# Causal attention moved into the first layer's block, started by token tile; context parts on GpSimd; signs as 32-bit numbers

## The chip, the cores and the metric

The kernel runs on all 8 cores of one Trainium2 chip: 4 sequences, two cores to each. A core holds all 256 tokens of its sequence (two tiles of 128) as far as it needs them, and owns 64 tokens of each tile from the second attention on. Nothing passes between cores. The metric is the device time in microseconds of the slowest core, the median of several executions.

## The reference, cut to what matters

Six blocks follow each other, each with a residual and a layernorm. The change is in the fourth block and at its two ends:

```
x = LN(x + L0_attn(x))                  # 32 heads of 8, decayed causal
x = LN(x + L0_graph(ctx, x))            # similarity graph, top 76 of 256
x = LN(x + L0_ffn(x))                   # ternary weights, Hadamard-rotated 8-bit activations
x = LN(x + L1_attn(x))                  # K_lat = x Wkc', V_lat = x Wvc'; K = K_lat Wku', V = V_lat Wvu';
                                        # Q = x WQ' + bQ; causal softmax over 16 heads of 16; out WO' + bO
x = LN(x + L1_xattn(x, ctx, ctx))       # 32 query heads of 8, 8 key heads, no mask
x = LN(x + L1_experts(x))               # 8 experts, top 2
```

The ternary weights are `clip(round(w / mean|w|), -1, 1) * mean|w|`; the kernel gets them from a sign (ScalarE) and a comparison with half the mean (VectorE).

## The kernel before

Three functions, `layer0`, `causal` and `cross_and_experts`, each open a block of their own, in which every engine has a hand-written order of instructions and waits on named semaphores. At the end of a block all engines meet; no instruction of the next block runs before that.

**End of `layer0` (the FFN).** The two token tiles go through the FFN one behind the other. For the hidden layer of 1024, VectorE and GpSimd do three butterfly steps (L776, L781, L881, L1017), TensorE turns the sums (L542), rotates them (L551, L552, L559), turns the rounded values (L571, `turn_hidden_rounded`) and multiplies by the down weights (L582, `down`). `keep_clock` issues matmuls of zeros (L495). VectorE makes the ternary weights (L964, L971) from 16-bit signs of ScalarE (L686, L690), which lie over `QM` and `QK`; it takes the maxima (L1029, L1034), adds the residual (L1056), and after a root on GpSimd (L157, L158) writes the normalised tile `M.X` (L164). GpSimd's last work ahead of the roots is L881 and the tile for the residual (L859).

**`causal`.** TensorE transposes both tiles of `M.X` (L1145), picks the core's own 128 columns with matmuls against a constant (L1149), and makes the latents (L1155), the queries of all four head groups (L1160), keys (L1165) and values (L1168); ScalarE and VectorE bring them to SBUF (L1268, L1270, L1274, L1279, L1326, L1328, L1338). The softmax is done in two passes over two pairs of head groups. `first_pass` puts the mask (L1174) and the scores (L1179) into four banks, VectorE takes the maxima (L1345), TensorE turns them (`turn_maxima`, L1194), VectorE adds them to the queries (L1353), and `second_pass` (L1203, L1210) makes the scores again, transposed and less their maxima. ScalarE takes exponentials (L1284), `weigh` multiplies by the values (L1223), and the sums are turned, normalised and turned back (L1357, L1231, L1362, L1363, L1236, L1290). The output product goes to bank 4 (L1253, L1263) on top of the core's own rows of `M.X` (L1247); VectorE adds the bias (L1378), and the layernorm ends the block with `M.XO` and `M.XP`.

In the same block the context is made ready for the next one: VectorE splits it into three bfloat16 parts in `M.CS` (`split`, L176 to L182), TensorE turns them into bank 6 (L1258), ScalarE copies them to `M.KX` (L1301); GpSimd clears `M.CS`, `M.QS`, `M.KX`, `M.VX` and this block's buffers (L1306 to L1318).

**`cross_and_experts`** starts with VectorE's split of the queries (L180) and ends with the output DMA.

## Time and profile before

| what | value |
|---|---|
| runs | 143.98, 144.02 and 152.3 us; median 144.02 |
| profiled execution, slowest core | 144.28 us |
| its span, cores 0 to 7 | 138.7, 142.6, 142.0, 141.4, 138.7, 142.0, 142.6, 140.7 us |
| what lies around the span | 1.68 us |
| busy, core 1 | TensorE 114.5, VectorE 91.7, ScalarE 68.1, GpSimd 43.2 us |
| granted TensorE clock, mean | 0.943 to 0.959 |

Spans go from a core's first to its last instruction. Times on the page are those of core 1. A granted clock of 1.00 is 2.4 GHz, 0.50 is 1.2 GHz. Matmuls overlap, so that the busy time of a group is start to end of a run of them; fp32 matmuls that aren't transposes show as two records each.

### The profile page before, as it was taken

The numbers are of one execution on the slowest core, as the hardware profiler recorded it, in microseconds if no ns is written. First come the engines' busy times: TensorE is split into PE (matmuls) and PEld (weight loads), VectorE is DVE, ScalarE is ACT, GpSimd is POOL, SyncE is SP. The second block draws the span as 40 slices with busy tenths as digits, with TensorE's granted clock in tenths as the row PEclk, the third lists the DMA queues.
The fourth block names the chain that finished last, engine by engine and source line by source line (L and its number), as shares of the span: only waits on it lengthen the run. The fifth ranks groups of instructions, "written<-read, shape, count | busy, mean of one in ns | idle before, by whom it ended". The sixth has DMA issues, their size and how long they took to land. (4 is left out here: it accounts for less than half of the span.)

```text
span 142.6 us, 2623 instructions; the slowest of 8 cores (138.7 to 142.6 us)
## 1 busy us (share of the span) xinstructions
PE 114.5 (80%) x990; PEld 72.4 (51%) x990; DVE 91.7 (64%) x246; ACT 68.1 (48%) x111; POOL 43.2 (30%) x81
## 2 busy tenths in 40 slices
PE   6999989997759789964699979840979977899960
PEld 2454354684514379842687546620745433544640
DVE  0038999987778999998272591347797651526631
ACT  3068899997574436663114006260436675032310
POOL 6046897224847347003770000003000000150002
PEclk9999999999999999999659999999569999999996
DMA  3999999899300000000000000000000000000001
GB/s 90 222 303 321 297 347 307 255 362 308 131 0 0 0 7 0 0 0 0 0 7 0 0 0 5 0 5 0 0 0 0 5 0 0 0 5 0 0 0 37
DMA packets 3180, 10.74 MB, mean 75 GB/s; under 512 B 608, under 2 KB 1120, under 8 KB 2528
## 3 DMA queue, kind: packets, MB, share of 16 engines
q1 hardware_dynamic: 3168, 10.57, 23.8%
q8 instruction: 8, 0.13, 0.4%
q14 instruction: 4, 0.03, 0.1%
HBM read 10.44 MB, written 0.13 MB: 74 GB/s over the span
## 5 line engine op out<-in xcount | busy, mean ns | idle before, releaser
L157 POOL TENSOR_SCALAR RS<-AG 128x1 f32<-128x1 f32 x7 | 3.7, 527 | 75.8 <-DVE AG L147 75.8
L664 ACT ACTIVATE PR<-PS,NEAR 128x1024 f32<-128x1024 f32 x12 | 12.9, 1122 | 0.9 <-PE PS L401 0.9
L1634 DVE TENSOR_REDUCE x_NM<-PS 128x4 f32<-128x1024 f32 x8 | 9.7, 1222 | 2.9 <-PE PS L1453 2.7
L1577 ACT ACTIVATE x_PR<-PS 128x512 f32<-128x512 f32 x16 | 8.6, 597 | 2.3 <-PE PS L1466 2.0
L825 POOL TENSOR_SCALAR_AFFINE_SELECT PR<-PR 128x1024 f32<-128x1024 f32 x8 | 8.6, 1096 | 0.6 <-ACT PR L664 0.6
L1444 PE MATMUL PS<-IDB,QS 128*128 128x128 bf16 x32 | 4.1, 278 | 5.2 <-DVE QS L178 5.2
L401 PE MATMUL PS<-QM,QK 32*128 32x512 f32 x48 | 6.8, 639 | 1.3 <-ACT PR L664 1.2
L1284 ACT ACTIVATE c_PR<-PS 128x768 f32<-128x768 f32 x4 | 3.0, 808 | 8.7 <-PE PS L1210 8.7
L1544 PE MATMUL PS<-GU,x_XT 128*128 128x512 f32 x16 | 7.1, 597 | 0.0
L1453 PE MATMUL PS<-KX,x_Q 128*128 128x256 bf16 x32 | 6.6, 346 | 0.3 <-ACT x_Q L1569 0.3
L928 DVE MAX8 M<-TK 128x8 f32<-128x256 f32 x18 | 6.7, 412 | 0.0
L1466 PE MATMUL PS<-x_Q,KX 128*128 128x512 bf16 x16 | 5.1, 383 | 1.8 <-ACT x_Q L1585 0.7
L421 PE MATMUL PS<-PR,VM 128*32 128x128 f32 x192 | 6.5, 276 | 0.0
L421 PEld LDWEIGHTS PS<-PR,VM 128*32 128x32 f32 x192 | 4.9, 110 | 3.1 <-issue 1.6
L932 DVE MATCH_REPLACE8 TK<-M,TK 128x256 f32<-128x256 f32 x16 | 6.4, 408 | 0.0
L1444 PEld LDWEIGHTS PS<-IDB,QS 128*128 128x128 bf16 x32 | 3.2, 128 | 6.1 <-DVE QS L178 5.6
L900 DVE TENSOR_SCALAR QM<-QK,NEAR 128x512 f32<-128x512 f32 x2 | 1.3, 700 | 7.6 <-ACT QK L634 7.6
L495 PE MATMUL PS<-WARM 128*128 128x512 bf16 x21 | 6.0, 379 | 0.0
L1345 DVE TENSOR_REDUCE c_NMX<-PS 128x4 f32<-128x1024 f32 x4 | 4.7, 1219 | 1.5 <-PE PS L1179 1.5
L359 PE MATMUL PS<-WARM 128*128 128x512 bf16 x10 | 4.4, 631 | 1.2 <-DVE WARM L896 1.2
L1569 ACT COPY x_Q<-PS 128x512 bf16<-128x512 bf16 x4 | 2.2, 588 | 6.4 <-PE PS L1444 6.4
L1475 PE MATMUL PS<-x_PR,VX 128*32 128x128 f32 x128 | 5.2, 279 | 0.1
(278 smaller groups left out, 291.2 us busy)
## 6 DMA issues: line engine op xcount, KB each, us to landing
GU<-in_GU SPq DMA_DIRECT2D x1, 2048.0 KB, 15.7
RAW<-in_gate SPq DMA_DIRECT2D x1, 1024.0 KB, 9.6
RAW<-in_up SPq DMA_DIRECT2D x1, 1024.0 KB, 12.7
RAW<-in_down SPq DMA_DIRECT2D x1, 1024.0 KB, 15.9
DN<-in_DN SPq DMA_DIRECT2D x1, 1024.0 KB, 17.4
...
```

The source lines that it names most:

```text
L401: nc.tensor.matmul(bank(M, 2 * (s % 3) + g % 2), KT[rows, o, kt * P:(kt + 1) * P], QM[rows, :, o, qt * P:(qt + 1) * P], start=True, stop=T ...
L421: last = nc.tensor.matmul(bank(M, 6 + qt)[32 * i:32 * i + 32, chunk * P:(chunk + 1) * P], VM[:, kt, V_AT[m] + chunk, i, :], PR[:, s, g % 2 ...
L495: nc.tensor.matmul(bank(M, at), M.WARM[:, 0:P], M.WARM[:, :], start=True, stop=True)
L664: nc.scalar.activation(PR[:, s, :, :, :].rearrange("p g i q -> p (g i q)"), bank(M, 2 * (s % 3), 2), ACT.Exp, bias=bias, scale=0.125).then ...
L825: nc.gpsimd.affine_select(out=v, in_=v, compare_op=ALU.is_ge, fill=0.0, base=0, pattern=[[0, 2 * I0], [1, P]], channel_multiplier=-1).then ...
L928: done[i] = t.inc(nc.vector.max(M8[:, i, :], TK[:, i, :] if k else SIM[:, i, :]))
L932: done[i] = t.inc(nc.vector.match_replace(TK[:, i, :], M8[:, i, :], TK[:, i, :] if k else SIM[:, i, :], LOWEST))
L1444: last = nc.tensor.transpose(bank(M, at).bitcast(BF16)[:, g * P:(g + 1) * P], pair, M.IDB[:, :])
L1453: last = nc.tensor.matmul(out[:, (g % 2) * S:(g % 2 + 1) * S], Q1[:, j, g, :], KX[:, half, j, :], start=True, stop=True)
L1544: last = nc.tensor.matmul(bank(M, EXPERTS + b), XT[:, c, :], M.GU[:, b, c, :], start=c == 0, stop=c == CH - 1)
L1577: nc.scalar.activation(PR[n % 3][:, kt, :, :].rearrange("p g q -> p (g q)"), bank(M, score_bank(n) + kt), ACT.Exp, scale=DX ** -0.5).then_ ...
L1634: nc.vector.tensor_reduce(NM[:, n // 2 * 2 * GX + n % 2:(n // 2 + 1) * 2 * GX:2], bank(M, 2 * (n % 2), 2).rearrange("p (g k) -> p g k", g=GX),
```

## The change

`causal` becomes a class, `Causal`, whose engine parts are called at the end of the streams of `layer0` (now `layer0_and_causal`), so that the two share one block. Its buffers lie over buffers of `layer0`. The parts by name:

- `tensor`: three mask products and four zero matmuls, then per token tile the turn (a product with a permutation that puts the core's own 64 tokens first), latents and keys; queries of the first pair of head groups, with their bias as a one-row product; `first_pass(0)`; the rest of the keys, values and queries; the other masks; and then the order shown at the end of it. `turn_maxima`, `second_pass`, `weigh`, `turn_sums` and `turn_back` are as before.
- Own rows of `M.X` are picked into bank 6, and VectorE adds the bias to them ahead of the maxima.
- The context's split goes from VectorE to GpSimd (`context_parts`), ahead of `normalised(1)`; TensorE turns it (`turn_context`) in place of three of four zero matmuls in the FFN; ScalarE's `KX` copies stand ahead of its attention work.
- The clearing of `M.VX`, `M.CS`, `M.QS`, `M.KX` goes to GpSimd's start.
- ScalarE's signs are written as float32, over `VM`, `QM` and the first two hidden tiles.
- `M.XO` is written behind `M.XP`. The constants have 1098 columns instead of 1290.

```diff
-C_SEL = C_KB + 1
-C_OWN = C_SEL + HALF
-C_MKQ = C_OWN + TPS * P
+C_PERM = C_KB + 1
+C_MKQ = C_PERM + P
...
-        M.BQ = sb("BQ", [P, HA // G0])
+        M.BQ = sb("BQ", [1, 2 * D])
...
-        layer0(M)
-        causal(M)
+        layer0_and_causal(M)
...
-        over_pair = QM[:, :, :, :].rearrange("p i o t -> p (i o t)").bitcast(BF16)
-        OVER = [over_pair[:, 0:2048], over_pair[:, 2048:4096], QK[:, :, :, :].rearrange("p k o t -> p (k o t)").bitcast(BF16)]
+        OVER = [VM[:, :, :, :, :].rearrange("p k u i w -> p (k u i w)"), QM[:, :, :, :].rearrange("p i o t -> p (i o t)"), early_steps[:, 0:2 * FF]]
...
+        floats = early_steps[:, 0:3 * FF]
+        attention = Causal(M, ONE=ONE, VM=FIRST[:, :], NMX=W["k"], XT=W["v"], LAT=QG, QT=W["g"], KT=RAW[0][:, 0:FF], PR=floats,
+                           CN=RAW[0][:, FF:FF + HF], NT=RAW[0][:, FF + HF:FF + HF + D], OT=RAW[0][:, FF + HF + D:2 * FF],
+                           Y=RAW[1][:, 0:D], OWN=RAW[1][:, D:2 * D], RD=RAW[1][:, 2 * D:2 * D + 4 * G0])
...
-            keep_clock(4, 3)
+            attention.turn_context(pe)
+            keep_clock(1, 3)
             turn_hidden_rounded(1)
             down(0)
             down(1)
+            attention.tensor(pe)
...
             act.preload_act_table(ACT.Exp)
+            attention.scalar(act)
...
+            nc.gpsimd.memset(M.VX[:, :, :, :].rearrange("p k h w -> p (k h w)"), 0.0)
+            nc.gpsimd.memset(M.CS[:, :, :, :, :].rearrange("p k h s d -> p (k h s d)").bitcast(F32), 0.0)
+            nc.gpsimd.memset(M.QS[:, :, :, :].rearrange("p h s d -> p (h s d)").bitcast(F32), 0.0)
+            nc.gpsimd.memset(M.KX[:, :, :, :].rearrange("p h j t -> p (h j t)").bitcast(F32), 0.0).then_inc(made, 1)
+            pool.wait_ge(made, 5)
+            for m in range(THIRD):
+                nc.gpsimd.memset(M.VX[:, :, m::THIRD, THIRD * DX + m], 1.0)
+            nc.gpsimd.memset(M.CS[:, :, :, len(K_SLOTS), 0:3].rearrange("p k h d -> p (k h) d"), 1.0).then_inc(made, 1)
...
             last_difference(1)
+            attention.context_parts(pool)
             normalised(1)
             for a in range(TPS):
                 norm_root(M, pool, t, [a], M.stats, 2 * TPS + a + 1, M.rooted)
+            attention.gpsimd(pool)
...
-                norm_apply(M, dve, Z[a], M.X[:, a:a + 1, :], [a], M.rooted, 2 * TPS + a + 1)
+                norm_apply(M, dve, Z[a], M.X[:, a:a + 1, :], [a], M.rooted, 2 * TPS + a + 1).then_inc(attention.x_ready, 1)
...
+            attention.vector(dve)
...
+    def turn_context(self, pe):
+        M, nc = self.M, self.M.nc
+        pe.wait_ge(self.cs, 1)
+        for j in range(KV // 2):
+            for kt in range(TPS):
+                last = nc.tensor.transpose(bank(M, 2).bitcast(BF16)[:, (j * TPS + kt) * P:(j * TPS + kt + 1) * P],
+                                           M.CS[:, kt, 2 * j:2 * j + 2, :, :].rearrange("p h s d -> p (h s d)"), M.IDB[:, :])
+        last.then_inc(self.cT, 1)
...
+        def first_mask(at):
+            nc.tensor.matmul(bank(M, at), M.IDB[:, :], mask, start=True, stop=False)
+        def turn_tokens(i):
+            pe.wait_ge(self.x_ready, i + 1)
             for c in range(CH):
+                last = nc.tensor.matmul(bank(M, 7)[:, c * P:(c + 1) * P], M.X[:, i, c * P:(c + 1) * P], perm, start=True, stop=True)
+            last.then_inc(self.xT, 1)
+        def own_rows(i):
+            nc.tensor.matmul(bank(M, 6)[HALF * i:HALF * i + HALF, 0:D], M.CST[:, C_PERM:C_PERM + HALF], M.X[:, i, :],
+                             start=True, stop=True).then_inc(self.own, 1)
+        def latents(i):
+            pe.wait_ge(self.xT_sb, i + 1)
             for c in range(CH):
+                last = nc.tensor.matmul(bank(M, 7)[:, D + i * P:D + (i + 1) * P], M.WCT[:, c, :], XT[:, c, i * P:(i + 1) * P],
+                                        start=c == 0, stop=c == CH - 1)
+            last.then_inc(self.lat, 1)
+        def biases(pair):
+            for n in (2 * pair, 2 * pair + 1):
+                nc.tensor.matmul(bank(M, 4)[:, n * P:(n + 1) * P], M.BQ[0:1, n * P:(n + 1) * P], self.ONE[0:1, :], start=n % 2 == 0, stop=False)
+        def queries(pair):
+            for n in (2 * pair, 2 * pair + 1):
                 for c in range(CH):
+                    own = XT[:, c, :].rearrange("p (i t) -> p i t", i=TPS)[:, :, 0:HALF]
+                    last = nc.tensor.matmul(bank(M, 4)[:, n * P:(n + 1) * P], M.WQ[:, c, n * P:(n + 1) * P], own,
+                                            start=False, stop=n % 2 == 1 and c == CH - 1)
+            last.then_inc(self.q_ps, 1)
+        def keys(n, at, first, cols):
+            return nc.tensor.matmul(bank(M, at)[:, first:first + cols.stop - cols.start], M.WUT[0:DC, n * P:(n + 1) * P], LAT[0:DC, cols],
+                                    start=True, stop=True)
+        for r in (0, 1, 3):
+            first_mask(r)
+        keep_clock(4)
+        turn_tokens(0)
+        own_rows(0)
+        pe.wait_ge(M.late_loaded, 16 * 8)
+        latents(0)
+        first_mask(2)
+        biases(0)
+        pe.wait_ge(self.lat_sb, 1)
+        turn_tokens(1)
+        for n in range(2):
+            last = keys(n, 5, n * S, slice(0, P))
+        last.then_inc(self.k_ps, 1)
+        latents(1)
+        queries(0)
+        pe.wait_ge(self.lat_sb, 2)
+        pe.wait_ge(self.k_sb0, 1)
+        for n in range(2):
+            last = keys(n, 5, n * S + P, slice(P, S))
+        last.then_inc(self.k_ps, 1)
+        own_rows(1)
+        def first_pass(pair):
+            for k in range(2):
+                n = 2 * pair + k
                 for r in range(G0):
+                    rows = slice(HEAD * r, HEAD * r + HEAD)
+                    last = nc.tensor.matmul(bank(M, 4 * pair + r)[:, k * S:(k + 1) * S], QT[rows, n, :], KT[rows, n, :],
+                                            start=False, stop=k == 1)
+                    if k:
+                        last.then_inc(self.score[r], 1)
+        pe.wait_ge(self.q_sb0, 1)
+        pe.wait_ge(self.k_sb1, 1)
+        first_pass(0)
+        pe.wait_ge(self.own_sb, 1)
+        for n in range(2):
+            keys(2 + n, 7, n * S, slice(0, S)).then_inc(self.k_ps, 1)
+            nc.tensor.matmul(bank(M, 6)[:, n * D:(n + 1) * D], LAT[DC:P, n * P:(n + 1) * P], M.WUT[DC:P, 0:D],
+                             start=True, stop=True).then_inc(self.v_ps, 1)
+        biases(1)
+        queries(1)
+        first_mask(5)
+        pe.wait_ge(self.k_sb1, 2)
+        first_mask(7)
+        pe.wait_ge(self.v_sb, TPS)
+        first_mask(6)
+        pe.wait_ge(self.q_sb1, 1)
+        first_mask(4)
...
+        turn_maxima(0)
+        first_pass(1)
+        second_pass(0)
+        turn_maxima(1)
+        second_pass(1)
+        pe.wait_ge(self.made, 1)
+        weigh(0)
+        turn_sums(0)
+        turn_back(0)
+        weigh(1)
+        turn_sums(1)
+        pe.wait_ge(self.o_sb, 1)
+        pe.wait_ge(self.ex, 3)
+        nc.tensor.matmul(bank(M, 4)[:, 0:D], self.OT[:, 0, :], M.WO[:, 0, :], start=True, stop=False)
+        turn_back(1)
+        pe.wait_ge(self.o_sb, 2)
+        nc.tensor.matmul(bank(M, 4)[:, 0:D], self.OT[:, 1, :], M.WO[:, 1, :], start=False, stop=True).then_inc(self.y_ps, 1)
...
+    def scalar(self, act):
+        M, nc = self.M, self.M.nc
+        one = M.CST[:, C_KB:C_KB + 1]
+        act.wait_ge(self.cT, 1)
+        for half in range(2):
+            rows = slice(DC * half, DC * half + DC)
+            nc.scalar.copy(M.KX[rows, half, :, :].rearrange("p j t -> p (j t)"), bank(M, 2).bitcast(BF16)[rows, :])
+        def turned(i):
+            act.wait_ge(self.xT, i + 1)
+            nc.scalar.copy(self.XT[:, :, i * P:(i + 1) * P], bank(M, 7)[:, 0:D].rearrange("p (c t) -> p c t", c=CH)).then_inc(self.xT_sb, 1)
+        def latents(i):
+            act.wait_ge(self.lat, i + 1)
+            nc.scalar.copy(self.LAT[:, i * P:(i + 1) * P], bank(M, 7)[:, D + i * P:D + (i + 1) * P]).then_inc(self.lat_sb, 1)
+        turned(0)
+        latents(0)
+        turned(1)
+        latents(1)
+        act.wait_ge(self.k_ps, 2)
+        nc.scalar.activation(self.KT[:, 0:2, P:S], bank(M, 5).rearrange("p (n k) -> p n k", k=S)[:, :, P:S], ACT.Identity,
+                             bias=one).then_inc(self.k_sb1, 1)
+        act.wait_ge(self.k_ps, 4)
+        nc.scalar.activation(self.KT[:, 2:4, :].rearrange("p n k -> p (n k)"), bank(M, 7), ACT.Identity, bias=one).then_inc(self.k_sb1, 1)
+        act.wait_ge(self.v_ps, TPS)
+        act.wait_ge(self.made, 1)
+        for kt in range(TPS):
+            nc.scalar.copy(self.VM[:, kt, :, 0:DA], bank(M, 6)[:, kt * D:(kt + 1) * D].rearrange("p (h d) -> p h d", d=DA)).then_inc(self.v_sb, 1)
+        act.wait_ge(self.q_ps, 2)
+        nc.scalar.copy(self.QT[:, 2:4, :].rearrange("p n q -> p (n q)"), bank(M, 4)[:, 2 * P:4 * P]).then_inc(self.q_sb1, 1)
...
+    def context_parts(self, pool):
+        M, nc = self.M, self.M.nc
+        t = M.pool_links
+        pool.wait_ge(M.late_loaded, 16 * 8)
+        src = M.CTX[:, :, :].rearrange("p k (h d) -> p (k h) d", d=DX)
+        rest = M.CR[:, :, :]
+        def slot(s):
+            return M.CS[:, :, :, s, :].rearrange("p k h d -> p (k h) d")
+        link(pool, t, nc.gpsimd.tensor_copy(slot(0), src))
+        nc.gpsimd.tensor_copy(slot(3), slot(0))
+        nc.gpsimd.tensor_copy(slot(5), slot(0))
+        link(pool, t, nc.gpsimd.tensor_tensor(rest, src, slot(0), ALU.subtract))
+        link(pool, t, nc.gpsimd.tensor_copy(slot(1), rest))
+        nc.gpsimd.tensor_copy(slot(4), slot(1))
+        link(pool, t, nc.gpsimd.tensor_tensor(rest, rest, slot(1), ALU.subtract))
+        nc.gpsimd.tensor_copy(slot(2), rest).then_inc(self.cs, 1)
+    def gpsimd(self, pool):
+        M, nc = self.M, self.M.nc
+        t = M.pool_links
+        link(pool, t, nc.gpsimd.memset(self.VM[:, :, :, :].rearrange("p k h w -> p (k h w)"), 0.0))
+        nc.gpsimd.memset(self.VM[:, :, :, DA], 1.0).then_inc(self.made, 1)
+        nc.gpsimd.memset(self.NMX[:, :, :, :].rearrange("p n r w -> p (n r w)"), 0.0).then_inc(self.made, 1)
+        for m in range(THIRD):
+            nc.gpsimd.tensor_copy(M.VX[:, :, m::THIRD, DX * m:DX * m + DX],
+                                  M.CTX[:, :, :].rearrange("p k (h d) -> p k h d", d=DX)[:, :, m::THIRD, :])
+        norm_root(M, pool, t, [0], M.stats, NORMS_BEFORE + 1, M.rooted)
+    def vector(self, dve):
+        M, nc = self.M, self.M.nc
+        t = M.dve_links
+        NMX, QT = self.NMX, self.QT
+        dve.wait_ge(self.k_ps, 1)
+        nc.vector.tensor_scalar(self.KT[:, 0:2, 0:P], bank(M, 5).rearrange("p (n k) -> p n k", k=S)[:, :, 0:P],
+                                M.CST[:, C_KB:C_KB + 1], None, ALU.add).then_inc(self.k_sb0, 1)
+        dve.wait_ge(self.q_ps, 1)
+        nc.vector.tensor_copy(QT[:, 0:2, :].rearrange("p n q -> p (n q)"), bank(M, 4)[:, 0:2 * P]).then_inc(self.q_sb0, 1)
+        dve.wait_ge(self.own, TPS)
+        nc.vector.tensor_tensor(self.OWN, bank(M, 6)[:, 0:D], M.WOB[:, :], ALU.add).then_inc(self.own_sb, 1)
+        dve.wait_ge(self.made, 2)
...
+        maxima(0, 0)
+        maxima(0, 1)
+        with_maxima(0)
+        maxima(1, 0)
+        maxima(1, 1)
+        with_maxima(1)
+        take_sums(0)
+        normalise(0)
+        take_sums(1)
+        normalise(1)
+        Y = self.Y
+        dve.wait_ge(self.y_ps, 1)
+        dve.wait_ge(self.own_sb, 1)
+        link(dve, t, nc.vector.tensor_tensor(Y[:, 0, :], bank(M, 4)[:, 0:D], self.OWN, ALU.add))
+        norm_stats(M, dve, t, Y, [0], M.stats)
+        dve.wait_ge(M.rooted, NORMS_BEFORE + 1)
+        xp = M.XP[:, :, :].rearrange("p (j g k) d -> p j g k d", g=GX, k=2)
+        y = Y[:, 0, :].rearrange("p (j k g d) -> p j k g d", k=2, g=GX, d=DX)
+        for k in range(2):
+            nc.vector.tensor_scalar(xp[:, :, :, k, :], y[:, :, k, :, :], M.AG[:, 0, 0:1], M.RS[:, 0:1],
+                                    ALU.subtract, ALU.mult)
+        nc.vector.tensor_scalar(M.XO[:, 0, :], Y[:, 0, :], M.AG[:, 0, 0:1], M.RS[:, 0:1], ALU.subtract, ALU.mult)
```

## Rows read from the trace of the kernel before

**Rows 1.** Timeline of core 1 (start, duration, engine, line, operation), layernorm to first scores

```profile
68.91 0.41 DVE L164 TENSOR_SCALAR X<-PR,AG,RS 128x256 f32<-128x256 f32 x1
70.09 0.41 DVE L164 TENSOR_SCALAR X<-PR,AG,RS 128x256 f32<-128x256 f32 x1 [0.77 <-POOL RS L158]
71.26 0.37 ACT L1268 COPY c_XT<-PS 128x256 f32<-128x256 f32 x1 [4.11 <-PE PS L1145]
72.45 2.02 PE L1155 MATMUL PS<-c_XT,WCT 128*128 128x256 f32 x4
79.67 1.15 PE L1179 MATMUL PS<-c_KT,c_QT 32*128 32x256 f32 x16
```

**Rows 2.** The same view, core 6

```profile
68.24 0.41 DVE L164 TENSOR_SCALAR X<-PR,AG,RS 128x256 f32<-128x256 f32 x1 [0.77 <-POOL RS L158]
94.64 0.42 DVE L1378 TENSOR_TENSOR c_Y<-PS,WOB 128x256 f32<-128x256 f32 x1 [1.52 <-PE PS L1263]
```

**Rows 3.** Windows of core 1 (busy by engine, granted clock, DMA share, GB/s)

```profile
68.00:70.00 2.00, 0.00 (x0) 0.00 (x0) 1.25 (x4) 0.00 (x0) 1.65 (x4) 1.00 0.00 0
72.00:75.00 3.00, 3.00 (x12) 2.64 (x12) 2.23 (x7) 0.37 (x1) 2.94 (x6) 0.50 0.01 3
```

**Rows 4.** Windows of core 6

```profile
69.00:75.00 6.00, 6.00 (x25) 5.64 (x26) 3.05 (x11) 0.75 (x2) 4.94 (x13) 0.50 0.02 4
```

**Rows 5.** Timeline of core 1, first scores to the residual

```profile
80.97 3.49 DVE L1345 TENSOR_REDUCE c_NMX<-PS 128x4 f32<-128x1024 f32 x3 [1.54 <-PE PS L1179]
83.39 0.44 PE L1194 MATMUL PS<-NEAR,c_NMX 128*128 128x128 f32 x2 [0.53 <-DVE c_NMX L1345]
87.38 1.12 PE L1210 MATMUL PS<-c_QT,c_KT 32*128 32x128 f32 x32
95.03 0.42 DVE L1378 TENSOR_TENSOR c_Y<-PS,WOB 128x256 f32<-128x256 f32 x1 [1.52 <-PE PS L1263]
98.35 0.23 DVE L180 CAST QS<-XP 128x128 bf16<-128x128 f32 x1 [0.30 <-PEq L1116]
```

**Rows 6.** Timeline of core 1, prices on TensorE at the full clock

```profile
59.11 2.05 PE L559 MATMUL PS<-CST,PR 128*128 128x128 f32 x16 [0.24 <-ACT PR L710]
62.30 1.03 PE L495 MATMUL PS<-WARM 128*128 128x512 bf16 x4
```

**Rows 7.** Timeline of core 1, VectorE and GpSimd beside each other in the FFN

```profile
55.92 0.93 DVE L1017 TENSOR_TENSOR PR<-PR 128x256 f32<-128x256 f32 x1
56.55 1.94 POOL L859 TENSOR_SCALAR X<-Y,AG,RS 128x256 f32<-128x256 f32 x1
56.77 0.68 DVE L781 TENSOR_TENSOR PR<-PR 128x512 f32<-128x512 f32 x1
59.90 1.28 DVE L971 SCALAR_TENSOR_TENSOR TDT<-RAW,HALVES,QK 128x1024 bf16<-128x1024 f32 x1
63.73 0.78 ACT L715 ACTIVATE PR<-PS,CST,f_SC 128x512 f32<-128x512 f32 x1 [1.07 <-DVE f_SC L1037]
```

**Rows 8.** Timeline of core 1, GpSimd alone, and beside a VectorE product

```profile
25.95 0.29 POOL L837 CAST IDB<-NEAR 128x128 bf16<-128x128 f32 x1
33.01 1.27 POOL L157 TENSOR_SCALAR RS<-AG 128x1 f32<-128x1 f32 x1 [6.13 <-DVE AG L147]
68.00 0.23 POOL L157 TENSOR_SCALAR RS<-AG 128x1 f32<-128x1 f32 x1 [9.51 <-DVE AG L147]
```

**Rows 9.** Timeline of core 1, ScalarE

```profile
65.87 1.28 ACT L766 ACT_TABLE_LOAD   x1
94.13 2.03 ACT L1301 COPY KX<-PS 64x1024 bf16<-64x1024 bf16 x2
```

**Rows 10.** Timeline of core 1, GpSimd at the start, and its longest clearing

```profile
10.73 1.76 POOL L806 TENSOR_SCALAR QM<-QK,NEAR 128x512 f32<-128x512 f32 x1 [7.58 <-ACT QK L634]
73.67 1.02 POOL L1311 MEMSET KX<- 128x1024 f32 x1
```

**Rows 11.** Timeline of core 0, start of the last block

```profile
95.00 0.23 DVE L180 CAST QS<-XP 128x128 bf16<-128x128 f32 x1 [0.30 <-PEq L1116]
```

368 lines of the change are left out of this document (117 added, 251 removed).

## Prediction

> **What bounds the kernel now.** I read the time by core first (the table of the profile), then the chain of waits, then the timeline of the slowest core around the causal stage, then windows with the granted clock. The chain alternates between engines; no engine is the bound of the whole. So a change is worth what it takes from the handing over in its stage. In the causal stage the reader is to see three stretches on core 1. From the second normalised tile (ready at 70.09 + 0.41 = 70.50 us) to the first scores (79.67) it takes 9.2 us [rows 1]. From there to the second pass of the second pair (87.38) it takes 7.7 us, and VectorE's maxima run nearly without a gap in it [rows 5]. From there to the add at L1378 (95.03) it takes 7.65 us [rows 5].
>
> The first stretch holds a price that isn't in the work: TensorE did nothing from 68 to 70 us, and then ran at a granted 0.50, the 1.2 GHz level, from 72 to 75 us [rows 3]. Core 6, equally long, had its tile 1.85 us earlier (68.65), but worked at 0.50 through 69 to 75 us [rows 4], and needed 26.0 us to its L1378 where core 1 needed 24.5 [rows 1, 2]. The slowest core now is either late or long at the low clock.
>
> **The change, part by part.** All times are core 1's of the profiled execution. At the full clock a record of an fp32 product of 128 columns costs 0.11 (16 in 2.05, less the last one's way out of about 0.15), a product has two records, so 0.22; one of 256 columns costs 0.44. A bfloat16 product of 512 columns costs 0.22 (4 in 1.03) [rows 6]. ScalarE's copy of 256 columns is 0.37 and VectorE's operation on 256 is 0.42 [rows 1, 5].
>
> *The clock.* Seven products, three masks and four of zeros, 7 x 0.22 = 1.5 us, follow `down(1)` and end at about 69.2, with the first tile ready at 68.91 + 0.41 = 69.32 [rows 1]. From there TensorE has work nearly without a break, so I sum with full-clock prices. With the old front at the full clock, L1155 would cost about 1.0 instead of 2.02 [rows 1]. In the trace TensorE kept 1.00 while it was idle from 68 to 70, and it fell after that [rows 3]; this idle time is what goes.
>
> *Front.* Turn of tile 0 at 69.36 (two products and the way out, 0.6), copy 0.37, to 70.35. Then on TensorE: latents 0.44 + 0.15 (result at 71.0), mask 0.22, bias products 0.44, free at 71.5. The second tile, ready at 70.50, therefore waits 1 us for TensorE. Its turn ends at 72.1, the copy at 72.5, latents(1) are issued until 72.95, queries(0), four products, until 73.85, the late keys until 74.3 and out at 74.45, ScalarE's copy until 74.85. Scores start at 74.9 instead of 79.67: 4.8 earlier. VectorE's copies of keys and queries (0.42 each) lie beside this. So do the own rows (2 x 0.44 on TensorE, the second in the 0.5 us before the scores). The barrier at the end of `layer0`, 70.50 to 70.82, is part of the 4.8.
>
> *Middle.* VectorE's first maxima start 1.30 after the scores, as now (80.97 less 79.67), so at 76.2, and two take until 78.6 (three took 3.49) [rows 5]. Meanwhile TensorE has to issue: scores 1.0, keys and values of two groups 0.9 (they share the rows of the array), bias 0.44, queries 0.88, four masks 0.88. That ends at 79.1, behind ScalarE's copies of keys, values and queries, which end at 78.8. So turning the maxima starts at 79.1, not 78.6, and `first_pass(1)` stands behind it: 79.35. VectorE gets the second pair's maxima at 80.65 and ends them at 83.0. VectorE is thus idle for 1.6 us (80.65 less 78.6 less one add of 0.42) where now it has maxima to take; this is the part of the gain that is given back. Turn 0.44, add 0.42, and the handing over seen before L1210 bring `second_pass(1)` to 84.3 instead of 87.38: 3.1 earlier.
>
> *End.* The rest is 7.65 now; the own rows leave it, but `weigh(1)` now stands behind `turn_back(0)`, which has to wait for VectorE's normalising, so that it starts no earlier against the pass than before. I take 0.1 off for the context's turn. L1378's place is reached at 91.85 instead of 95.03: 3.2 earlier. `M.XO` behind `M.XP` changes an order, not a sum: both still stand ahead of the barrier.
>
> *Context on GpSimd.* Eight instructions, six copies or casts of 128 elements at 0.29 [rows 8] and two subtractions. None of that size is shown; the bounds are a cast (0.29) below and the slow one-input tile of 256 above (L859, 1.94, of which 0.68 is waiting for L781) [rows 7]; half of the remaining 1.26 is 0.6. With 0.45 for each, and 0.3 for the four waits in between, the sum is 2.9. It starts when L781 ends, at 57.45, and meets L971 at 59.90 [rows 7]. The two take turns at a resource: GpSimd's 0.23 became 1.27 beside a VectorE product with two inputs in SBUF [rows 8], and L1017 took 0.93 instead of 0.42 beside L881 [rows 7]. So GpSimd ends at about 61.7 (bounds 60.2 and 63.8). TensorE needs it at 62.3, where the four zero matmuls now stand [rows 6], and has nothing else before 64.51, when ScalarE's rounding ends (63.73 + 0.78) [rows 7]; the turn (0.5) and one zero matmul fit if GpSimd is done by 63.7. The price is not there but on VectorE: L971 can start up to 0.45 late behind a subtraction, and the maxima L1029 stand right behind it. I take 0.2 (bounds 0 and 0.6). The residual's tile, L859, moves to about 63; it is needed only behind `down(0)`.
>
> *`KX` copies on ScalarE*, 2.03, run behind the table load from 67.15 to 69.2 [rows 9]; the first turned tile comes at 69.95. Price 0. If the table load came 0.8 later, the front would pay it one for one.
>
> *Clearing at the start.* Four buffers at 1.02 or less each plus four small ones, under 4.5 us, in GpSimd's 7.58 us of idle before L806 [rows 10]: price 0. *Signs as 32-bit.* With float32 inputs VectorE takes 0.42 for 256 elements and 0.68 for 512 [rows 5, 7], so about 1.23 for 1024, against 1.28 with 16-bit signs [rows 7]: 0 to -0.05 for each of six; four stand ahead of the roots, and I take -0.1. ScalarE's side is unpriced, as it writes one element either way: between -0.1 and 0.1, taken as 0. *Constants* and the bias as one row: fewer bytes, landed long before their use; 0.
>
> **Sum.** -3.2 + 0.2 - 0.1 = -3.1. Core 1: 142.6 to 139.5, plus 1.68 around it, 141.2; the profiled execution stands 0.26 above the median, so 140.9 us (144.02 less 3.1). Core 6 would gain 1.4 more, as it leaves 6 us at the low clock, and fall behind core 1.
>
> **Rivals.**
>
> *The late core was chance.* Which core is late in its inputs isn't set by the kernel. If no core starts as late as core 1, core 6's case sets the end: from its tile at 68.65, 21.35 us to the add (91.85 less 70.50), 90.0 instead of 94.64. That is -4.6 + 0.1, so 139.5 us. For it speaks that cores 1 and 6 tie now; against it that among eight cores one tends to be late.
>
> *The clock falls nonetheless.* Turn, copy, latents and copy of one tile leave small gaps, and a fall may come in the front. Core 6 was 3 us longer at 0.50 than core 1 and needed 1.5 us more [rows 2 to 4], so a microsecond there costs 0.5; three to five of them cost 1.6 to 2.6: 142.5 to 143.5 us, where the change would have gained its order of work but not the clock. Against it: TensorE is idle for under 0.5 us at a time, not for the 2 us of the window ahead of the fall [rows 3]. The Trainium skill, TensorE: Matmul & The Clock Gate, section Part 1, says that the throttled state is the default and that activity lifts it; by that rule the zero matmuls and the dense front keep the clock up, and the trace agrees in so far as the fall came behind the empty window.
>
> *The signs free GpSimd.* If only the 16-bit signs made VectorE and GpSimd exclude each other, the roots would no longer wait behind L964: four times 1.0, of which perhaps 3 count, 137.5 us. Against it: L781 and L1017, float32 on both sides, held GpSimd up and were held up just the same [rows 7]. The Trainium skill, SBUF — State Buffer, section Who interferes with whom, says that a VectorE instruction with two SBUF inputs contends with a GpSimd instruction that reads SBUF, of whatever type; by that rule the roots wait as before, and the trace agrees, 1.94 beside float32.
>
> *Slower: TensorE waits for GpSimd in the FFN.* `turn_context` stands ahead of `turn_hidden_rounded(1)`, `down(0)` and `down(1)`. Each microsecond by which the context comes after 63.7 goes to the end. To eat the gain it would have to come at 66.8, to be slower by 2% (146.9) at 69.7: 12.3 us for eight instructions, 1.5 each against 0.29 to 0.6. Rows of eight elements 128 bytes apart could cost more than the rows shown, and L971 adds 1.3; I don't see a factor of three.
>
> **How the numbers follow.** About 2% is what a measurement of this kernel can tell from no change; here that is 141.1 below and 146.9 above. Forecast 0.55, with its own range of 140.0 to 142.0 (front and middle each uncertain by 0.5), of which 0.30 lies below 141.1. Chance of a late core 0.18, all faster. Clock 0.15, all within. Signs 0.05, faster. Slower 0.07. That gives faster 0.53, same 0.40, slower 0.07. The range 138.8 to 143.4 leaves out signs, slower, and a third of the clock's case, 0.17. The last block is not changed; from its first cast to the end it took 44.25 us on core 1 and 43.7 on core 0 (spans 142.6 and 138.7) [rows 5, 11], and this spread of 0.6 is in the range too.
>
> **What would show it.** In the profile after: a granted clock of 1.00 from 67 us to the end of the stage (the clock step); first scores 4.4 us behind the second tile and `second_pass(1)` 13.8 behind it; a gap of VectorE of 1.5 to 2 us between the second and third maxima, released by TensorE; the add at 21.4 behind the tile; GpSimd's eight instructions ending before 63.7 with TensorE not waiting for them; L971's successor up to 0.5 late; roots still 1.2 us beside L964's successor. I would be wrong if the clock is 0.50 in the stage, if `turn_context` is released by GpSimd, or if the small handings over, of which I priced each at 0.05 or less, are 0.2: there are eleven in the front and middle, and 141.1 is only two of them away.

## The result, and the profile after

The changed kernel took 142.79 us (median of 4 executions, 141.35 to 143.52) beside 144.41 for the kernel before: ratio 0.9881 [0.9845, 0.9918]. Two later sets gave 141.50 (0.9827 [0.9802, 0.9852]) and 142.83 (0.986 [0.9818, 0.9901]). The forecast was 140.9, 2.2% faster. The sign was right, and each interval lies below 1; but the gain, 1.2 to 1.7%, was a half to four fifths of the forecast and stays under the 2% from which the prediction speaks of faster (it gave that 0.53, and "same" 0.40). The experiments below show that it did not come from where I had placed most of it.

Some executions have several cores at a granted 0.81 from early on and take some 4 to 7% longer; the ratios leave them out as far as a set has others, and where it has hardly any (the second and third set of experiments, kernel before 152.55 and 152.86), I compare the stages of cores at the same clock.

The cores of the profiled execution after (span, mean granted clock):

```profile
core 0: 138.8 us, clock 0.975
core 1: 139.0 us, clock 0.975
core 2: 141.0 us, clock 0.944
core 3: 140.7 us, clock 0.953
...
core 7: 139.5 us, clock 0.975
```

Cores 2 and 3 end 1.2 to 1.5 us behind the next core. Here is core 2 in windows: sums for PE, PEld, DVE, ACT and POOL, then the granted clock, the DMA share and GB/s.

```profile
68.00:75.00 7.00, 6.92 (x48) 5.05 (x51) 2.34 (x4) 1.75 (x5) 2.26 (x7) 1.00 0.00 0
75.00:92.00 17.00, 13.96 (x204) 9.16 (x197) 7.40 (x12) 5.15 (x10) 0.00 (x0) 1.00 0.01 2
96.00:98.00 2.00, 0.80 (x8) 0.77 (x8) 1.83 (x10) 0.15 (x1) 0.14 (x1) 0.50 0.00 0
130.00:133.00 3.00, 2.80 (x13) 2.04 (x12) 1.41 (x6) 1.25 (x4) 0.00 (x0) 0.81 0.00 0
133.00:136.00 3.00, 3.00 (x13) 2.24 (x12) 0.21 (x1) 0.50 (x2) 0.00 (x0) 0.81 0.00 0
```

Two things are to be seen. The clock is 1.00 through the whole causal stage (on all eight cores), where core 1 had 0.50 from 72 to 75 and core 6 from 69 to 75 [rows 3, 4]. And near the end core 2 is at 0.81, a level that no core of the profile before shows there; its last block (from its first cast to the end of the span) takes 45.6 us against 43.9 on core 7, which is at 1.00 there.

The timeline of core 2 in the causal stage (start, duration, engine and line, tiles, number of instructions, idle time ahead and who ended it):

```profile
67.60 0.71 PE L1180 MATMUL PS<-CST,X 128*128 128x128 f32 x4 [0.29 <-DVE X L161]
68.24 0.65 PE L1184 MATMUL PS<-X,CST 128*64 128x256 f32 x2
68.87 0.68 PE L1190 MATMUL PS<-Wv,WCT 128*128 128x128 f32 x4
69.39 0.38 PE L1175 MATMUL PS<-MQK,IDB 128*128 128x512 bf16 x1
69.69 0.71 PE L1196 MATMUL PS<-ONE,BQ 1*128 1x128 f32 x4
70.33 0.71 PE L1180 MATMUL PS<-CST,X 128*128 128x128 f32 x4
70.97 0.71 PE L1207 MATMUL PS<-QG,WUT 64*128 64x128 f32 x4
71.61 0.71 PE L1190 MATMUL PS<-Wv,WCT 128*128 128x128 f32 x4
72.16 1.06 PE L1202 MATMUL PS<-Wv,WQ 128*128 128x128 f32 x8
73.15 0.71 PE L1207 MATMUL PS<-QG,WUT 64*128 64x128 f32 x4
73.78 0.65 PE L1184 MATMUL PS<-X,CST 128*64 128x256 f32 x2
74.51 1.15 PE L1238 MATMUL PS<-RAW,Wg 32*128 32x256 f32 x16
...
68.23 0.95 POOL L1398 MEMSET FIRST<- 128x1024 f32 x1
...
68.31 1.01 DVE L161 TENSOR_SCALAR X<-PR,AG,RS 128x256 f32<-128x256 f32 x1 [0.77 <-POOL RS L155]
75.79 2.36 DVE L1422 TENSOR_REDUCE Wk<-PS 128x4 f32<-128x1024 f32 x2 [0.90 <-PE PS L1238]
80.73 2.36 DVE L1422 TENSOR_REDUCE Wk<-PS 128x4 f32<-128x1024 f32 x2 [0.75 <-PE PS L1238]
...
92.51 0.43 DVE L141 BATCH_NORM_STATS2 ST<-RAW 128x6 f32<-128x256 f32 x1
```

L161 is the second tile, L1180 a tile's turn, L1184 the own rows, L1190 latents, L1196 the bias products, L1207 keys, L1202 queries, L1238 the scores of `first_pass`, L1422 the maxima, L141 the first statistic of the layernorm. TensorE issues without a gap, and still the first scores come only at 74.51. Between the second and the third maxima VectorE stands for 2.6 us less one addition.

Cores differ in when their tile is ready (the second tile's instruction starts between 66.72 and 70.09 before, between 66.75 and 68.50 after), so I measure all that follows from the start of the second tile's instruction (`X1`; L164 before, L161 after) on the same core. A core on which X1 comes at about 70 us is called late. The "stage" is from X1 to the first statistic behind the last addition. It took 25.37 to 25.39 on three cores before and 26.34 to 26.86 on five; after, it takes 24.19 or 24.20 on all eight.

| us behind X1 | before, core 1 [rows 1, 5] | forecast | after, core 2 |
|---|---|---|---|
| first scores | 9.58 | 4.8 | 6.20 |
| `second_pass(1)` | 17.29 | 14.2 | 16.05 |
| last addition | 24.94 | 21.8 | 23.74 |

### The profile page after: what moved, and what is told of

It reads as the page before. It is cut to its first block and busy times, and to the rows that moved or that the text cites. A ratio compares the mean times of both kernels' runs of the same rounds, so it can differ in the third digit from the quotient of the medians.

```text
span 141.0 us, 2635 instructions; the slowest of 8 cores (137.7 to 141.0 us)
## 1 busy us (share of the span) xinstructions
PE 114.8 (81%) x1003; PEld 71.4 (51%) x1003; DVE 89.4 (63%) x236; ACT 69.1 (49%) x112; POOL 45.5 (32%) x90
## 5 line engine op out<-in xcount | busy, mean ns | idle before, releaser
L1623 PE MATMUL PS<-GU,x_XT 128*128 128x512 f32 x16 | 7.6, 632 | 0.0
L1422 DVE TENSOR_REDUCE Wk<-PS 128x4 f32<-128x1024 f32 x4 | 4.7, 1221 | 1.6 <-PE PS L1238 1.6
L1361 ACT ACTIVATE PR<-PS 128x768 f32<-128x768 f32 x4 | 3.0, 808 | 5.2 <-PE PS L1280 5.2
L358 PE MATMUL PS<-WARM 128*128 128x512 bf16 x10 | 4.4, 631 | 1.2 <-DVE WARM L908 1.2
L494 PE MATMUL PS<-WARM 128*128 128x512 bf16 x18 | 5.4, 379 | 0.0
## 6 DMA issues: line engine op xcount, KB each, us to landing
RAW<-in_up SPq DMA_DIRECT2D x1, 1024.0 KB, 12.7
```

The source lines that it names most:

```text
L1623: last = nc.tensor.matmul(bank(M, EXPERTS + b), XT[:, c, :], M.GU[:, b, c, :], start=c == 0, stop=c == CH - 1)
```

## Experiments

**The clock alone, and the change without its zeros.** Four kernels, beside the kernel before at 143.93 us. The changed kernel as it is:

> The changed kernel, unedited, to see how its time scatters. Theory A (the last block's low clock of 0.81 on two cores was chance and has nothing to do with the change): the executions fall into two groups, about 141.3 us where every core runs its last 14 us at 1.00, and 142.7 to 143 where one or two run at 0.81; the kernel before shows the same second group now and then. Theory B (the change makes the last block dearer by itself): nearly every execution is at 142.7 or above. The causal stage, from the start of the second tile's instruction on VectorE to the first statistic behind the last addition, is 24.2 us on every core by both.

Measured 141.50 us (141.33 to 141.57); in its profiled execution no core is at 0.81 (each is at 1.00 from 104 to 136 us). In all, the changed kernel had 14 executions without cores at 0.81 from early on: eight at 141.2 to 141.7 and six at 142.7 to 143.5. In three of the six, one or two cores are at 141.0 to 141.6 with a mean clock of 0.971 or 0.972: not at a low clock for long. In the profiled one of these (143.35 us, in the last set), core 5's X1 is at 70.82, where the others have 66.9 to 68.2: it is late. In the other three a core of 141 or more has 0.932 to 0.956; one of them is the profiled execution above, with its 0.81. Theory A holds in its form (two groups), but its cause was only part of it: a late core, which the kernel before has in its profile too [rows 1], does the same as the 0.81.

```diff
             down(0)
             down(1)
+            keep_clock(12)        # end of layer0, kernel before
```

> The kernel before with twelve zero products (2.6 us) behind the last product of the FFN, in the window in which TensorE did nothing; no other edit. Theory C (most of what the change gained is the clock): the granted clock is 1.00 through the causal stage, the stage takes 23.5 to 24.2 us on every core instead of 25.4 to 26.9, and the time is 141 to 142, equal to the changed kernel's. Theory D (the order of work is worth something by itself, as I forecast): the stage takes 24.8 to 25.2, and the time is 142.5 to 143.5. If the clock falls nonetheless, the time is 144.

Measured 140.88 us (ratio 0.9776 [0.9752, 0.9801]), and the stage is 23.73 on all eight cores. Its core 2, windows and timeline:

```profile
66.00:69.00 3.00, 2.41 (x12) 0.88 (x9) 1.91 (x6) 0.00 (x0) 1.71 (x4) 1.00 0.00 0
69.00:75.00 6.00, 5.94 (x44) 5.34 (x44) 4.19 (x12) 2.48 (x8) 5.21 (x13) 1.00 0.00 1
```

```profile
65.66 2.75 PE L495 MATMUL PS<-WARM 128*128 128x512 bf16 x12
69.06 0.63 PE L1146 MATMUL PS<-NEAR,X 128*128 128x128 f32 x4 [0.65 <-PEq L254]
70.36 1.08 PE L1156 MATMUL PS<-c_XT,WCT 128*128 128x256 f32 x4
76.25 1.15 PE L1180 MATMUL PS<-c_KT,c_QT 32*128 32x256 f32 x16
...
68.33 0.41 DVE L164 TENSOR_SCALAR X<-PR,AG,RS 128x256 f32<-128x256 f32 x1 [0.77 <-POOL RS L158]
77.56 3.49 DVE L1346 TENSOR_REDUCE c_NMX<-PS 128x4 f32<-128x1024 f32 x3 [1.54 <-PE PS L1180]
92.06 0.43 DVE L144 BATCH_NORM_STATS2 ST<-c_Y 128x6 f32<-128x256 f32 x1
```

One line does more than the whole change. The latents that took 2.02 at the low clock [rows 1] take 1.08, and the stage loses 1.64 to 1.66 on the cores that had been at 0.50 for some 3.4 us (before: 25.38) and 3.05 on core 2, low for some 6.8 (before: 26.78): 0.45 to 0.49 for each. Theory C holds. (L495 are the zero products, L1156 the latents, L1180 the scores, L1346 the maxima, L144 the statistic.) At equal clock the old order of work is **0.47 us shorter** than the new one (23.73 against 24.20), so D falls with its sign. The new order reaches its first maxima 1.75 sooner (7.48 against 9.23), and loses 2.2 behind that: VectorE's third and fourth maxima end 14.78 behind X1 in the new order and, with no gap in the first three, 14.18 in the old.

```diff
-        for r in (0, 1, 3):
-            first_mask(r)
-        keep_clock(4)
...
-        first_mask(2)
+        for r in range(4):
+            first_mask(r)
```

> The changed kernel without the four zero products and with the three early masks moved behind the first latents, so that TensorE has nothing to do between the last product of the FFN and the first tile, about 1.9 us. By the clock step of the prediction the granted clock falls to 0.50 some 2 us later and stays there for 3 to 6 us, at 0.5 us for each: the stage takes 25.5 to 27 us instead of 24.2 and the time is 1.5 to 2.5 us above the changed kernel's. By the rival (the dense front alone keeps the clock): 24.2 plus 0.3 to 0.6 for the three masks, clock 1.00.

Measured 144.39 us (ratio 1.0021 [0.9998, 1.0044]): nothing of the gain is left, though the edit costs something by itself too, since the masks now stand in the front (first scores 6.84 behind X1 for 6.20 where the clock stays up). The profile shows both cases side by side. Core 0 falls, core 3 doesn't:

```profile
core 0 of [0, 1, 2, 3, 4, 5, 6, 7], span 142.0 us
...
66.00:68.00 2.00, 0.92 (x5) 0.70 (x6) 1.17 (x4) 0.89 (x1) 1.72 (x4) 0.86 0.00 0
68.00:70.00 2.00, 2.00 (x7) 1.18 (x8) 0.80 (x1) 0.37 (x1) 1.74 (x6) 0.50 0.03 8
...
core 3 of [0, 1, 2, 3, 4, 5, 6, 7], span 143.1 us
...
69.00:71.00 2.00, 1.27 (x7) 0.75 (x7) 1.20 (x4) 0.92 (x2) 1.73 (x4) 1.00 0.00 0
71.00:73.00 2.00, 2.00 (x13) 1.31 (x12) 0.45 (x1) 0.27 (x1) 1.39 (x6) 1.00 0.03 8
```

Cores 0, 2 and 5 fell ahead of the scores (first scores 8.40 to 8.45, stage 27.27, 26.40, 27.11); cores 1, 4 and 7 did not and took 24.85, which is 24.20 and the three masks. Cores 3 and 6 kept 1.00 in the front and fell at 92 and 90 us, ahead of the end of the stage: 25.61 and 25.55. Both texts were right on some cores; the slowest core is one that fell, or, as core 3 here, a late one (X1 at 70.44). So of the 2.9 us between 144.39 and 141.50 the masks are 0.65, and on core 2 the low clock is 1.55 for 3.2 us of it.

```diff
+        pool.wait_ge(self.x_ready, 2)
         link(pool, t, nc.gpsimd.memset(self.VM[...], 0.0))
```

> The changed kernel with GpSimd's clearing of the values' buffer behind the second tile instead of beside it; the tile's instruction on VectorE took 1.01 us beside it, 0.41 the first. Theory E (TensorE is the bound of the front, its queue is full until 1.0 us behind the tile): the instruction is back at 0.41 and the time does not change, within 0.1 us. Theory F (the late tile is what the forecast missed): the stage's first scores come 0.6 us earlier and the time falls by 0.5 to 0.6.

The tile's instruction is back at 0.41, and the stage stays 24.20 on seven cores (the eighth, 24.87, had its clock fall at 90 us). 141.86 us (141.32 to 142.91). The stage follows theory E: a collision that more than doubles an instruction cost nothing, because TensorE takes the second tile only 2.0 us behind X1. The time is 0.36 above the changed kernel's, where E asked for 0.1 at most; the stages don't show why.

**What the new order pays.** Four kernels, with medians of 153.51, 150.27, 149.78 and 152.93 us in the order below beside 152.55 for the kernel before; what follows is read from stages. "At 0.81" is a granted clock of 0.81 through the stage.

```diff
-        own_rows(0)           # between turn_tokens(0) and latents(0)
-        own_rows(1)           # ahead of first_pass(0)
         turn_sums(0)
+        pe.wait_ge(self.ex, 3)
+        own_rows(0)           # into bank 4, start=True, stop=False
+        own_rows(1)
         turn_back(0)
```

> The changed kernel with the two products that gather the core's own rows (0.65 us of TensorE each) taken out of the front and put behind the first sums, as one accumulation with the output product; VectorE adds the output bias there alone, as in the kernel before. Theory G (the front is as long as TensorE's queue of short fp32 groups, each 0.64 us where I priced 0.44): the first goes between turn and latents of tile 0 and delays the second tile's turn by 0.2 to 0.3, the second stands in the last 0.65 before the scores, of which the copy of the keys covers all but 0.1; the first maxima start 7.1 behind the second tile's instruction instead of 7.47, the stage takes 23.8 to 24.0 instead of 24.20, and the time is 141.2. Theory H (the front is set by the chain of copies, not by the queue): 7.47 and 24.20 stay.

No core was at 1.00, and four fell further, to 0.50 for 3 us from about 75 us, ahead of the scores (stage 28.4). On the other four the first maxima stood at 8.65 to 8.69 behind X1, where the changed kernel has 8.74 to 8.77 at that clock (in the next set), and the stage 27.12 to 27.17 against 27.21 to 27.24 on the cores that stayed at 0.81 to its end. Gain 0.1 at most: theory H for the own rows. Why four cores fell here isn't shown.

```diff
-        biases(0)             # and biases(1)
-        nc.vector.tensor_copy(QT[:, 0:2, :], bank(M, 4)[:, 0:2 * P])
+        nc.vector.tensor_tensor(QT[:, 0:2, :], bank(M, 4)[:, 0:2 * P], M.BQ[:, 0:2] (broadcast), ALU.add)
-        nc.scalar.copy(self.QT[:, 2:4, :], bank(M, 4)[:, 2 * P:4 * P])
+        for n in (2, 3): nc.scalar.activation(self.QT[:, n, :], ..., ACT.Identity, bias=M.BQ[:, n:n + 1])
```

> The changed kernel with the bias of the queries added by the copies out of PSUM, as in the kernel before, instead of by two groups of four short products (0.64 us each). Theory G: 0.6 us less in the front and 0.6 less in the stretch in which VectorE waits for TensorE between the maxima, so maxima at 6.9 instead of 7.47, the third at 11.2 instead of 12.42, the stage 23.0 instead of 24.20, and the time 140.3. Theory H: maxima stay at 7.47, the third at 11.8 at best.

On cores 0 and 4, at 1.00: maxima at 7.05, the third at 11.62, stage 23.40. G had asked for 6.9, 11.2 and 23.0, H for 7.47 and 11.8: it lies between. Taking 0.64 of TensorE out of the front gave 0.42, and out of the middle 0.38. The rest is behind ScalarE: in the middle the four masks take 1.30 for 1.03, as the last of them waits for ScalarE, whose copy of the second queries is now two instructions, 0.65 for 0.37. On cores 1 and 5 the clock fell at 89 us and the stage was 24.2; their last block took 44.1, for 43.8 and 43.9 on cores 0 and 4.

> The two edits together (own rows late, bias in the copy). Theory G: front 1.0 to 1.3 shorter, middle 0.6 shorter, stage 22.3 to 22.6, time 139.7; below the kernel before with twelve zero products (stage 23.73, 140.88). Theory H: stage 23.6 or more.

At 0.81 on all cores: maxima at 8.06 to 8.10 and a stage of 25.9, against 8.15 to 8.17 and 26.0 for the bias alone. The own rows add 0.1, far from G's.

```diff
         ... outputs(1), y_ps
+        keep_clock(13)
...
         (last block, ahead of the first turn)
+        8 zero products into bank 3
```

> The changed kernel with thirteen zero products behind the output product and eight ahead of the first turn in the last block, in the 5 us in which TensorE has nothing to do there. Now every core runs at 0.50 for 6 to 8 us from about 94 us. Theory I (this low clock costs the last block something, as it did in the causal stage, at up to 0.5 us for each): the clock stays 1.00, the last block takes 42.5 instead of 43.9 to 44.2 and the time is 140. Theory J (VectorE is the bound there, busy 12.4 of the first 15 us, so the clock is free): the last block loses at most 0.3, the time is 141.2.

```profile
94.00:100.00 6.00, 4.63 (x36) 2.63 (x36) 5.38 (x18) 2.24 (x4) 0.70 (x2) 1.00 0.00 0
126.00:137.00 11.00, 6.24 (x28) 4.18 (x26) 4.17 (x14) 2.19 (x6) 0.79 (x2) 1.00 0.04 12
```

That is core 0; it and core 1 needed 43.12 and 43.11 from the first cast to the end, against 43.8 to 44.2 at 0.50 in the same stretch (after: 0.50 from 96 to 98, above). Worth 0.7 to 1.1: neither I (1.5) nor J (0.3 at most). In the changed kernel VectorE is busy for 12.3 to 12.7 us of 95 to 110, and still TensorE's clock counts. The one execution without 0.81 from early on took 142.73; seven of its cores have a mean clock of 0.975 to 0.985, where these two have 1.00 and 0.99, so the gain did not reach its time; where their clock was low isn't kept.

**The small terms.** Medians of 151.79 and 151.75 us beside 152.86.

> The changed kernel with ScalarE's signs as 16-bit numbers again, all else as changed. My term was -0.1 for the 32-bit signs, so the products that read them take 1.28 instead of about 1.25, the time rises by 0 to 0.1, and GpSimd's roots wait as before. If the rival held (only 16-bit signs make the two engines exclude each other), the second tile comes 2 us or more later than in the changed kernel. The causal stage is 24.2 by either.

> The changed kernel, in which GpSimd makes only the first of the eight parts of the context (the other parts stay at their cleared value, so the last block's scores are computed from a coarser context; the work of every other engine is unchanged). My term was +0.2 for GpSimd's work beside VectorE in the FFN: VectorE's product L983 takes 1.28 instead of 1.40 us, the second tile comes 0.1 to 0.4 earlier, the time falls by that. If the context costs nothing there, the second tile stays, within the scatter of 1 us between cores.

VectorE's first ternary product L976, GpSimd's first and last part, VectorE's butterfly L783 beside the first, GpSimd's L869 behind the parts and VectorE's product L983 on core 2 of the changed kernel, and then L983 on core 2 of the kernel without the parts:

```profile
30.89 1.29 DVE L976 SCALAR_TENSOR_TENSOR TUT<-RAW,HALVES,QM 128x1024 bf16<-128x1024 f32 x1
...
54.53 0.48 POOL L1386 CAST CS<-CTX 128x128 bf16<-128x128 f32 x1
54.78 0.77 DVE L783 TENSOR_TENSOR PR<-PR 128x512 f32<-128x512 f32 x1
57.49 0.29 POOL L1393 CAST CS<-CR 128x128 bf16<-128x128 f32 x1
57.77 1.24 POOL L869 TENSOR_SCALAR X<-Y,AG,RS 128x256 f32<-128x256 f32 x1
...
58.00 1.40 DVE L983 SCALAR_TENSOR_TENSOR TDT<-RAW,HALVES,PR 128x1024 bf16<-128x1024 f32 x1
```

```profile
57.16 1.28 DVE L983 SCALAR_TENSOR_TENSOR TDT<-RAW,HALVES,PR 128x1024 bf16<-128x1024 f32 x1
```

The first ternary product on core 1 of the kernel before, whose X1 is at 70.09:

```profile
32.91 1.28 DVE L964 SCALAR_TENSOR_TENSOR TUT<-RAW,HALVES,QM 128x1024 bf16<-128x1024 f32 x1
```

From the start of the first product L983 (L971 before) to X1 it takes 10.19 to 10.20 before, 10.31 to 10.33 in the changed kernel, 10.31 to 10.32 with 16-bit signs, and 10.19 to 10.20 without the parts. So the seven parts taken out cost **0.12**, by way of L869, which is pushed beside L983. That is not all, as this kernel keeps the first part. From VectorE's first ternary product (L964 before, L976 after, cores at 1.00) to X1 it takes 37.17 to 37.22 before, 37.40 to 37.44 in the changed kernel and 37.28 to 37.29 without the seven parts: **0.22** in all. The other 0.1 is the butterfly beside the first part, 0.77 in both kernels where it took 0.68 before (L781, [rows 7]); that the first part is what lengthens it is likely, not shown. The signs' width costs and gives **nothing** (forecast -0.1): with 16-bit signs the same way takes 37.40 to 37.42.

**Versions that could beat both.** Medians of 149.87 (0.9825 [0.9765, 0.9886]) and 150.95 (0.9894 [0.986, 0.9928]).

> The changed kernel with the bias in the copy, the own rows late, the clearing behind the second tile, and 21 zero products between the causal stage and the last block. From the cores at full clock of the runs so far: stage 23.3 (bias alone gave 23.40), last block 43.1 (the zeros at the end gave 43.11): a span of 68.4 + 23.3 + 2.9 + 43.1 = 137.7 on a core with its tile at 68.4, and 139.4 us. If the longer queue of TensorE in the tail delays the weighing: stage 24 and 140.1.

Cores 2 and 3, at 1.00: stage 23.39 and 23.42, last block 43.07 and 43.09. As expected.

> The kernel before, its order of work untouched, with zero products in both windows in which TensorE has nothing to do (12 ahead of the causal stage, 21 ahead of the last block). By the rows so far: stage 23.73, last block 43.1, so 68.4 + 23.75 + 2.9 + 43.1 = 138.1 in the span and 139.8 us; the clock 1.00 from 66 us to the end. If the last block's low clock costs nothing in this kernel: 140.9, as with the first twelve alone.

Stage 23.73 on cores 0, 1, 4 and 5; their clock went to 0.81 at about 126 us, and the last block took 44.1 to 44.4. Two other executions have two cores each with a mean clock of 0.991 to 1.00, so with no long stretch at 0.81. Their spans are 136.1, 137.7, 136.4 and 137.5 us. The cores of this kind in the four-edit kernel above have 136.7, 137.7, 136.3, 137.9, 136.3 and, once, 139.5. So at full clock nothing here tells the repaired old order from the edited new one; at 0.81 the new one's stage is shorter, 25.9 against 27.0.

The last set, with nearly all cores at full clock:

> The changed kernel once more, beside the next three on one chip, as the last two sets ran with most dies at a granted 0.81 and their times say little. At full clock: stage 24.20 us, time 141.3 to 141.6.

> The kernel before with twelve zero products ahead of the causal stage, once more. If the order of work of the changed kernel is the slower one at equal clock (stage 23.73 against 24.20), it is 0.4 to 0.7 us faster than the changed kernel, about 140.9; if the 140.88 of the first time was scatter between chips, the two are equal.

> The changed kernel with the bias in the copy. Cores at full clock had maxima at 7.05, the third at 11.62 and a stage of 23.40, with 24.2 where the clock fell before the end of the stage. Open is what its time is: 140.7 if the slowest core is one of full clock in the stage, 141.3 if it is one of the others.

> Bias in the copy, own rows late, clearing later, zeros ahead of the last block. Two cores at full clock gave a stage of 23.40 and a last block of 43.08, so 137.7 in the span for a tile at 68.3, and 139.4 us. If the zero products bring on the granted 0.81 in the last microseconds, as it was on four cores of the kernel before with 33 zero products: 140.5 to 141.

| one chip, kernel before 144.09 | us | ratio |
|---|---|---|
| changed kernel | 142.83 | 0.986 [0.9818, 0.9901] |
| before, 12 zero products | 140.75 | 0.9756 [0.9726, 0.9785] |
| changed, bias in the copy | 140.95 | 0.9783 [0.9756, 0.9810] |
| changed, four edits | 139.56 | 0.9706 [0.9677, 0.9734] |

The intervals of the first two don't meet: the order of work is a loss in time too. In the first set it was 0.62 (141.50 against 140.88), near the 0.47 of the stage and the 0.22 of the FFN. Here the changed kernel missed its expectation by 1.2, and the difference is 1.5 by the ratios. Part of that is late cores: three of six executions of the changed kernel have one (those from 142.70 up), and two of six of the other (142.44, 142.47). The median of the executions without one is 141.64 against 140.39; what of that goes beyond 0.69 isn't explained. The bias in the copy had 23.39 to 23.41 on seven cores and 24.29 on core 1, where the clock fell at 89 us; its time lies between its two expectations. The last row is the fastest, 0.2 from its expectation. Of its lead of 1.2 over the second row most is the zeros ahead of the last block (0.7 to 1.1 above); the order gives 0.33 in the stage (23.40 against 23.73) and takes 0.22 in the FFN. The page of its slowest core has this row of granted clock, in 40 slices of the span:

```profile
PEclk9999999999999999999999999999999999999998
```

For the kernel after it is

```profile
PEclk9999999999999999999999999965599999998887
```

And this is its front on core 6:

```profile
67.48 0.71 PE L1180 MATMUL PS<-CST,X 128*128 128x128 f32 x4 [0.29 <-DVE X L161]
68.75 0.68 PE L1190 MATMUL PS<-Wv,WCT 128*128 128x128 f32 x4 [0.55 <-ACT Wv L1334]
69.79 0.71 PE L1180 MATMUL PS<-CST,X 128*128 128x128 f32 x4
...
73.97 1.15 PE L1235 MATMUL PS<-RAW,Wg 32*128 32x256 f32 x16 [0.66 <-ACT RAW L1345]
```

With own rows and biases gone, TensorE waits for ScalarE's copies in the same places (0.55 ahead of the latents, 0.66 ahead of the scores). That is why these edits gave less than their TensorE time.

## Why the prediction was right or wrong

*The clock.* Right, and worth more than I used it for. With the zero products the clock is at 1.00; taking them away lets it fall ahead of the scores on three cores of eight, and one of these or a late one ends last; putting twelve into the kernel before gives the stage 1.65 on a core like core 1. The price of 0.5 for each microsecond, from [rows 2 to 4], measured 0.45 to 0.49. The Trainium skill, TensorE: Matmul & The Clock Gate, section Part 1, says that activity lifts the clock and that the throttled state is the default; these runs agree: ahead of the scores 1.00 on all eight cores with the zeros, 0.50 on three of eight without them.

*The front: the step that failed.* I took -4.8; it was -3.4 (first scores 9.58 to 6.20). Of it the clock is 1.66 and the order 1.72, where my sum left 3.1 for the order. By its steps on core 2, from the first tile's end at 67.55: latents issue after 1.32 (I had 1.03), the second tile's turn after 2.78 (2.18), and then turn to latents 1.28 (1.0), latents to queries 0.55 (0.45), to the late keys 0.99 (0.9), to the scores 1.36 (1.05). That is 1.4 too much, in two parts. About 0.5 lies where TensorE works off its queue. The price per record came from sixteen alike in a row (2.05 [rows 6]); in groups of four other records the next group starts 0.64 later for the turn, bias products and keys and 0.52 to 0.55 for the latents, not 0.44. 0.04 of that is my arithmetic: 2.05 less 0.15, divided by 16, is 0.12 and not 0.11. The other 0.9 lies in the three places where a product goes through ScalarE and back to TensorE (turn to latents twice, keys to scores): ScalarE starts 0.74 to 0.75 behind the start of the group, where I had 0.6, and TensorE 0.15 behind the copy's end, where I had at most 0.05. That was the case I had named as making me wrong, small handings over of more than 0.05. I had also not followed that turning the second tile waits for ScalarE's copy of the first latents, since the program puts both into the same bank. In the changed kernel the bias products fill that wait; taking them away brought 0.42 for 0.64 for that reason.

*The middle.* I took 1.7 given back; it was 2.1 (9.85 from scores to `second_pass(1)` against 7.71 [rows 1, 5]). The mechanism was as told, the gap of VectorE released by TensorE, with 2.2 us of idle time instead of 1.6. TensorE's queue from the first scores to the turn of the maxima took 4.64 for my 4.2: 0.20 more in the bias products, 0.16 in the keys and values, 0.11 in the queries.

*The sum of the order.* -3.1 in the front against +1.7 made a net gain of 1.4. Measured at equal clock: -1.72 and +2.13, and 0.05 in the end, a loss of 0.47. A difference of two large terms with an error of 1.4 in one of them has no reliable sign. The forecast still got the sign of the whole, because the clock alone (1.66 on core 1) is larger than this loss. I never made the sum that zeros_in_before tests: the old order at the full clock. One line in the prediction prices L1155 at it (1.0; it measured 1.08), and the rest of the front I left at the price of the new order alone.

*The end.* -0.1 forecast, +0.04 measured.

*Context on GpSimd.* 0.22 for 0.2, partly by luck: eight instructions in 3.25 us for 2.9, but they start beside L783 and not behind it, are over before L983 starts, and it is L869 that meets L983, not a subtraction. TensorE never waited for them. *Signs.* 0 for -0.1. The rival in which they free GpSimd falls: on core 5 the first instruction of a root takes 1.27 and 1.20 in the FFN, as before.

*Which core ends last.* Core 1 of the profile was a late one; most executions before are ended by cores like core 6. On these the stage lost 2.66 (26.86 to 24.20) and the last block at least 0.4 (44.6 to between 43.8 and 44.2), while the FFN takes 0.22 more. That makes 142.6 to 139.8 in the span and the 141.5 of the second measurement, 0.6 above the forecast. The rival "the late core was chance" had the right core and the wrong sum, 139.5, with the same 2.0 us missing as on core 1. That 141.50 lies in my own range of 140.0 to 142.0 is luck: what the front lacked, the longer low clock of such cores made up for. The first median, 142.79, lies in the band of the rival "the clock falls nonetheless" (142.5 to 143.5), and that is chance too, as the clock did not fall in the stage on any core.

*The last block* I had held constant at 43.7 to 44.25. It took 45.6 and 45.4 on the two cores at 0.81, 1.5 us more than the others; with executions in which a core is slower or later than the rest the first median is 142.79. Whether the change invites the 0.81 is open: near the end it stood in one of three profiles of the changed kernel, and not in that of the kernel before; in the second and third set every kernel had it on many cores.
